# A two-layer gated cross-attention block: the first keys go from SBUF to their blocks, staging moves behind the row loads, and the step times are set anew

**Profile.** How to read it: one execution, slowest core, us unless ns; L and a number is a source line. 1 busy time by engine, 2 the same in 40 slices (tenths; PEclk the granted TensorE clock), 3 DMA queues, 4 the chain that set the end, 5 groups by cost and what they waited for, 6 DMA issues and landing times.

```text
span 686.6 us, 11049 instructions
## 1 busy us (share of the span) xinstructions
PE 595.2 (87%) x3664; PEld 467.9 (68%) x3664; DVE 470.5 (69%) x1153; ACT 444.2 (65%) x827; POOL 246.0 (36%) x511
## 2 busy tenths in 40 slices
PE   0441798889999999999999999999999999999886
PEld 0221476667787877777777878777777777777665
DVE  4431667676877778686868688786868686867453
ACT  2311646758676767667676867676776768678851
POOL 4302334443433425152434343351525242431220
PEclk9985889999999999999999999999999999999999
DMA  8342404000000000000000000000000000000000
GB/s 271 110 70 61 187 16 102 16 9 14 14 15 14 9 17 17 16 17 15 16 17 16 14 15 17 14 8 17 17 7 11 7 11 7 10 7 7 3 8 16
DMA packets 24135, 21.19 MB, mean 31 GB/s; under 512 B 9888, under 2 KB 23120, under 8 KB 23120
## 3 DMA queue, kind: packets, MB, share of 16 engines
q1 hardware_dynamic: 21632, 13.27, 7.6%
q0 software_dynamic: 1888, 4.87, 2.4%
q10 hardware_dynamic: 560, 2.36, 1.0%
HBM read 12.80 MB, written 5.24 MB: 26 GB/s over the span
## 4 chain that ended last, share of the span: by engine, by line
PE 69%; ACT 10%; SPq 6%; DVE 5%; issue 5%; DMA 3%; POOL 1%; DVEq 0%
PE bank L647 14%; PE bank L650 13%; PE bank L655 12%; PE bank L689 7%; PE bank L649 7%; PE bank L730 7%; PE bank L721 4%; SPq L311 3%; ACT pt L564 2%; DVE work L1001 2%; PE bank L718 2%; PE bank L801 1%; PE bank L719 1%; ACT work L589 1%; ACT qt L557 1%
## 5 line engine op out<-in xcount | busy, mean ns | idle before, releaser
L564 ACT ACTIVATE pt<-bank 128x512 f32<-128x512 f32 x192 | 107.7, 607 | 18.4 <-PE bank L721 14.6
L957 DVE TENSOR_REDUCE q<-bank 128x4 f32<-128x512 f32 x128 | 85.2, 687 | 20.6 <-PE bank L689 18.3
L647 PE MATMUL bank<-w_r,at_hi 128*128 128x352 f32 x256 | 88.5, 346 | 7.5 <-DVE ht_lo L1089 6.3
L612 ACT ACTIVATE ht_hi<-bank 128x512 fp32r<-128x512 f32 (+1 forms) x96 | 51.2, 550 | 59.5 <-PE bank L655 59.5
L650 PE MATMUL bank<-w_r,at_lo 128*128 128x352 f32 x256 | 82.6, 324 | 0.0
L1001 DVE SCALAR_TENSOR_TENSOR work<-bank,cw,work 128x176 f32<-128x176 f32 x128 | 45.4, 396 | 48.7 <-PE bank L650 24.0
L435 POOL TENSOR_SCALAR lose<-lose 128x256 bf16<-128x256 bf16 x32 | 15.0, 469 | 162.4 <-DVE lose L1017 161.3
L1089 DVE TENSOR_TENSOR ht_lo<-bank,ht_hi 128x512 fp32r<-128x512 f32 (+1 forms) x96 | 57.5, 613 | 10.4 <-ACT ht_hi L612 9.8
L957 DVE TENSOR_REDUCE q0b<-bank 128x4 f32<-128x512 f32 x64 | 42.5, 687 | 28.1 <-PE bank L689 28.1
L647 PEld LDWEIGHTS bank<-w_r,at_hi 128*128 128x128 f32 x256 | 48.4, 189 | 17.1 <-issue 12.4
L655 PE MATMUL bank<-ident,work 128*128 128x128 f32 x336 | 51.2, 278 | 6.3 <-DVE work L1001 3.0
(11 more groups left out here) (159 smaller groups left out, 1607.9 us busy)
## 6 DMA issues: line engine op xcount, KB each, us to landing
w_r<-in_w POOLq DMA_DIRECT2D x1, 3168.0 KB, 12.2
x<-in_x SPq DMA_DIRECT2D x16, 128.0 KB, 2.1
work<-in_w_up ACTq DMA_DIRECT2D x2, 1024.0 KB, 7.1
k<-kd SPq DMA_DIRECT2D x128, 12.0 KB
out<-y SPq DMA_DIRECT2D x16, 128.0 KB, 1.7
w_r<-in_w POOLq DMA_DIRECT2D x1, 1536.0 KB, 6.9
kd0a<-down_hi SPq DMA_DIRECT2D x8, 128.0 KB, 5.8
k0a<-kd0a SPq DMA_DIRECT2D x64, 16.0 KB, 1.7
```

Of the source, the lines that this page charges most:

```text
L564: act.activation(pt[:, g, :], PV[g % 2][:, :], ACT.Exp, scale=float(HD[L]) ** -0.5)\
L612: act.activation(ht_hi[:, 4 * t:4 * t + cols // P, :], DOWN[b][:, 0:cols].rearrange("p (k t) -> p k t", t=P), ACT.Copy)\
L647: pe.matmul(o, a_hi, w_hi, start=first, stop=False, skip_group_check=free)
L957: dve.tensor_reduce(o, QK[(1 + m) % 2][:, :].rearrange("p (g t) -> p g t", t=T), AX.X, ALU.max, negate=True).then_inc(S["a_r"], step)
```

**Starting point.**

| | us |
|---|---|
| median of 3 runs (lowest, highest) | 687.39 (686.73, 689.52) |
| profiled execution, its own time | 688.91 |
| its span in the profile | 686.6 |
| TensorE busy | 595.2 (87%) |
| VectorE, ScalarE, GpSimd busy | 470.5, 444.2, 246.0 |
| chain of waits: TensorE, ScalarE, SP's queue, VectorE | 69%, 10%, 6%, 5% |

**Reference program.**

```
x = x + tanh(g_xattn[0]) * (attention0(layernorm(x), ctx) @ Wc.T + bc)   # 16 heads in 4 groups, head size 16
x = x + tanh(g_ffn[0])   * ffn0(layernorm(x))                            # silu(gate)*up, keep 2 of each 4, down; inner size 1024
x = x + tanh(g_xattn[1]) * attention1(layernorm(x), ctx)                 # 32 heads in 8 groups, head size 8
x = x + tanh(g_ffn[1])   * experts(layernorm(x))                         # 8 experts, the best 2 weighted, and a shared one; inner size 176
```

**Change tried.**

- **DRAM staging.** Instead of three arrays in the arrangement of the blocks there are two, `kd_h` (rounded) and `kd_l` (low part), in that of the keys, each written with one transfer. The reloads pick the rows: 12 transfers per sequence for layer 0 (before 8), 24 for layer 1 (before 8).
- **First keys.** The load of the keys is cut in two: the columns of sequences 0 and 1 (`HEAD`, 256 of 2048) first, on SP; the rest on ScalarE's queue, ahead of the up weights. ScalarE and VectorE round and split the head first and the rest in steps of their own (`round_keys`, `split_keys`). The blocks of sequences 0 and 1 are filled by transfers from `kh` and `kl` in SBUF: sequence 0's rounded keys by SP, its low part by ScalarE's queue, behind the up weights; sequence 1's by SP, after the rows of sequence 1 and the values of both.
- **Order on SP.** Staging (`stage_keys`, with the down weights) stands behind the loop's first turn, so after the row load of sequence 2; the loads for layer 1 (`first_keys_1`) behind the third turn.
- **Constants.** What only layer 1 needs (`late_constants`, `one_hot_1`) and what VectorE and ScalarE prepared ahead of all steps (`prepare`) become steps in the sorted order; GpSimd zeroes `k0a`. New waits (`c_late`, `c_k1`, `c_vec` at sequence 0's sum) go with it.
- **Step times.** All of `TIMES` is set anew, and the single parts have their times there; the expert load `load_w13` is planned at 2689 instead of 40000, `load_w2` at 69069 instead of 80000, `split_down` at 37520 instead of 60000. TensorE's two rows of layer 0 below stand for the rest.

The diff, cut to its core (lines that only moved and removed blocks, which stand in the kernel above, are left out):

```diff
...
+kd_h = nc.dram_tensor("kd_h", (C, B * T), F32, kind="Internal").ap()
+kd_l = nc.dram_tensor("kd_l", (C, B * T), F32, kind="Internal").ap()
...
     "PE": {
-        (0, 0): [-652, 2407, 2457, 7356, 10110],
-        (1, 0): [16966, 19161, 19321, 19974, 19975, 24712, 27137, 29584, 32100],
+        (0, 0): [552, 3643, 3644, 9256, 11102],
+        (1, 0): [17028, 19036, 19037, 21365, 22218, 24774, 27257, 31031, 33671],
...
+        (0, 0): [-8697, -884, 3887],
+        "one_hot_1": [-3033],
+        "late_constants": [22429],
+        "load_w13": [2689],
+        "load_w2": [69069],
...
+        "prepare": [3345],
+        "round_keys": [7537],
+        "round_up": [12214],
+        "round_down": [34130],
...
+        "prepare": [-5456],
+        "split_keys": [13319],
+        "split_up": [17363],
+        "split_down": [37520],
...
+    steps += [(TIMES[name][part.__name__][0], -1, 0, part()) for part in once]
...
+HEAD = 2 * T
...
-    sp.dma_start(kt_raw, ctx_t).then_inc(S["ld_kt"], 16)
+    def load_x(i, s):
+        sp.dma_start(x0[s][:, :], x[i]).then_inc(ld_x[s], 16)
+    def load_ct(i, s):
+        sp.dma_start(ct[s][:, :], ctx_kv[i]).then_inc(ld_ct[s], 16)
+    def load_cl(i, s):
+        sp.dma_start(cl[s][:, :], ctx_kv[i]).then_inc(ld_cl[s], 16)
+    def load_k0(i, s, hi, lo):
+        cols = slice(T * i, T * (i + 1))
+        for g in range(G0):
+            rows = slice(HD0 * g, HD0 * (g + 1))
+            for r in (BLK * g, BLK * g + HD0) if hi is not None else ():
+                sp.dma_start(k0a[s][r:r + HD0, g, :].bitcast(F32), hi[rows, cols]).then_inc(ld_k0[s], 16)
+            if lo is not None:
+                sp.dma_start(k0b[s][BLK * g:BLK * g + HD0, g, :].bitcast(F32), lo[rows, cols])\
+                    .then_inc(ld_k0[s], 16)
+    def load_k1(i, s):
+        cols = slice(T * i, T * (i + 1))
+        for g in range(G1):
+            rows = slice(HD1 * g, HD1 * (g + 1))
+            for a, part in enumerate((kd_h, kd_h, kd_l)):
+                r = BLK * (g % 4) + HD1 * a
+                sp.dma_start(k1[s][r:r + HD1, g, :].bitcast(F32), part[rows, cols]).then_inc(ld_k1[s], 16)
+    sp.dma_start(kt_raw[:, 0:HEAD], ctx_t[:, 0:HEAD]).then_inc(S["ld_kt"], 16)
+    load_x(0, 0)
...
+    sp.wait_ge(S["c_mem"], 9)
     sp.wait_ge(S["c_kh"], 1)
...
+    load_k0(0, 0, kh.bitcast(F32), None)
+    load_x(1, 1)
+    load_ct(0, 0)
+    load_ct(1, 1)
     sp.wait_ge(S["c_kl"], 1)
...
+    sp.wait_ge(S["c_oh"], 2)
+    load_k0(1, 1, kh.bitcast(F32), kl.bitcast(F32))
+    def stage_keys():
+        sp.wait_ge(S["c_kh"], 2)
+        sp.dma_start(kd_h, kh.bitcast(F32)).then_inc(S["scratch"], 16)
+        sp.wait_ge(S["c_kl"], 2)
+        sp.dma_start(kd_l, kl.bitcast(F32)).then_inc(S["scratch"], 16)
+        sp.dma_start(down_raw, w_down.rearrange("(k p) n -> p k n", p=P)).then_inc(S["ld_down"], 16)
+        sp.wait_ge(S["scratch"], 16 * 2)
+    def first_keys_1():
+        for s in range(2):
+            load_cl(s, s)
+        sp.wait_ge(S["c_k1"], 2)
+        for s in range(2):
+            load_k1(s, s)
...
+            load_ct(i + 2, i % 2)
...
-            (load_k0 if L == 0 else load_k1)(i + 2, i % 2)
+            if L == 0:
+                load_k0(i + 2, i % 2, kd_h, kd_l)
+            else:
+                load_k1(i + 2, i % 2)
...
+        if t == 0:
+            stage_keys()
+        if t == 2:
+            first_keys_1()
...
     pool.memset(ident[:, :], 0.0).then_inc(S["c_mem"], 1)
+    pool.memset(pt[:, 0, :], 0.0).then_inc(S["c_mem"], 1)
+    pool.memset(q0a[:, :, :, :], 0.0).then_inc(S["c_mem"], 1)
     pool.memset(neg_half[:, :], -0.5).then_inc(S["c_mem"], 1)
...
+    pool.wait_ge(S["c_mem"], 2)
     pool.affine_select(out=ident[:, :], in_=ident[:, :], compare_op=ALU.not_equal, fill=1.0,
                        base=0, pattern=[[-1, P]], channel_multiplier=1).then_inc(S["c_sel"], 1)
-    for half_, row in ((0, HD0), (2, 3 * HD1)):
+    def one_hot_rows(half_, row):
         v = pt[:, half_, :].rearrange("p (g t) -> p g t", g=4)
-        pool.affine_select(out=v, in_=v, compare_op=ALU.not_equal, fill=1.0, base=-row,
-                           pattern=[[-BLK, 4], [0, T]], channel_multiplier=1).then_inc(S["c_sel"], 1)
+        return pool.affine_select(out=v, in_=v, compare_op=ALU.not_equal, fill=1.0, base=-row,
+                                  pattern=[[-BLK, 4], [0, T]], channel_multiplier=1)
+    one_hot_rows(0, HD0).then_inc(S["c_sel"], 1)
+    for t in k0a:
+        pool.memset(t[:, :, :].bitcast(F32), 0.0).then_inc(S["c_mem"], 1)
+    pool.memset(q0b[:, :, :, :], 0.0).then_inc(S["c_mem"], 1)
+    for t in v0:
+        pool.memset(t[:, :, :], 0.0).then_inc(S["c_mem"], 1)
+    pool.wait_ge(S["c_mem"], 9)
     for t in v0:
         pool.memset(t[:, :, HD0:HD0 + 1], 1.0).then_inc(S["c_sel"], 1)
...
+    def one_hot_1():
+        pool.memset(pt[:, 2, :], 0.0).then_inc(S["c_mem"], 1)
+        pool.wait_ge(S["c_mem"], 10)
+        one_hot_rows(2, 3 * HD1).then_inc(S["c_sel"], 1)
+        yield
+    def late_constants():
...
+        pool.memset(q1[:, :, :, :], 0.0).then_inc(S["c_late"], 1)
+        pool.memset(w2_r[:, NT1 - 1, :].bitcast(F32), 0.0).then_inc(S["c_late"], 1)
+        for t in v1:
+            pool.memset(t[:, :, :], 0.0).then_inc(S["c_late"], 1)
+        pool.memset(half[:, :], 0.5).then_inc(S["c_late"], 1)
+        pool.memset(tie[:, :, :, :], 0.0).then_inc(S["c_late"], 1)
...
+            if i == 0:
+                pool.wait_ge(S["c_vec"], 1)
...
-    act.activation(kh, kt_raw, ACT.Copy).then_inc(S["c_kh"], 1)
+    act.activation(kh[:, 0:HEAD], kt_raw[:, 0:HEAD], ACT.Copy).then_inc(S["c_kh"], 1)
+    act.dma_start(kt_raw[:, HEAD:], ctx_t[:, HEAD:]).then_inc(S["ld_kt"], 16)
     for k in range(KT):
         act.dma_start(up_raw[k], w_up[k * P:(k + 1) * P, :]).then_inc(S["ld_up"], 16)
...
+    act.wait_ge(S["c_kl"], 1)
+    act.wait_ge(S["c_oh"], 1)
+    for g in range(G0):
+        act.dma_start(k0b[0][BLK * g:BLK * g + HD0, g, :].bitcast(F32),
+                      kl[HD0 * g:HD0 * (g + 1), 0:T].bitcast(F32)).then_inc(ld_k0[0], 16)
+    def prepare():
+        act.wait_ge(S["ld_small"], 16 * 5)
+        act.activation(tg[:, :], graw[:, :], ACT.Tanh).then_inc(S["c_tg"], 1)
+        act.activation(gate_hi, gate_raw[:, :, :], ACT.Copy).then_inc(S["c_hi"], 1)
+        act.wait_ge(S["ld_wc"], 16)
+        act.activation(wc_hi[:, :, :], wc_raw, ACT.Copy).then_inc(S["c_hi"], 1)
+        yield
+    def round_keys():
...
+        act.wait_ge(S["ld_kt"], 16 * 2)
+        act.activation(kh[:, HEAD:], kt_raw[:, HEAD:], ACT.Copy).then_inc(S["c_kh"], 1)
...
-        act.wait_ge(S["scratch_k1"], 16 * 3 * G1)
+        act.wait_ge(S["scratch"], 16 * 2)
+        for s in range(2):
+            act.wait_ge(ld_k0[s], 16 * 3 * G0)
...
-                pe.wait_ge((ld_k0 if L == 0 else ld_k1)[c], 16 * 8 * use(i))
+                pe.wait_ge((ld_k0 if L == 0 else ld_k1)[c], 16 * (3 * G[L]) * use(i))
...
+    dve.wait_ge(S["c_sel"], 2)
+    for s in range(2):
+        dve.tensor_copy(k0b[s][:, :, :], pt[:, 0, :].rearrange("p (g t) -> p g t", g=4)).then_inc(S["c_oh"], 1)
     dve.wait_ge(S["c_kh"], 1)
...
+    dve.tensor_tensor(kl[:, 0:HEAD], kt_raw[:, 0:HEAD], kh[:, 0:HEAD].bitcast(F32), ALU.subtract)\
+       .then_inc(S["c_kl"], 1)
+    def prepare():
...
+    def split_keys():
+        dve.wait_ge(S["c_kh"], 2)
+        dve.tensor_tensor(kl[:, HEAD:], kt_raw[:, HEAD:], kh[:, HEAD:].bitcast(F32), ALU.subtract)\
+           .then_inc(S["c_kl"], 1)
...
```

More of the change, by code:

```diff
@@ L246, in merge @@
                     steps += [(SLOT * n + t, n, h, run) for t in TIMES[name][h, L]]
-            steps += [(t, -1, 0, run) for t, run in weights]
+            steps += [(TIMES[name][part.__name__][0], -1, 0, part()) for part in once]
             for *_, run in sorted(steps, key=lambda s: s[:3]):
@@ new lines, in late_constants @@
+            def late_constants():
[5 more added lines that the diff above has]
+                pool.memset(tie[:, :, :, :], 0.0).then_inc(S["c_late"], 1)
+                pool.wait_ge(S["c_late"], 6)
+                for t in v1:
+                    for r in range(2):
+                        pool.memset(t[:, 4 * r:4 * r + 4, ROW * r + HD1:ROW * r + HD1 + 1], 1.0)\
+                            .then_inc(S["c_late"], 1)
+                pool.affine_select(out=tie[:, 0], in_=tie[:, 0], compare_op=ALU.is_ge, fill=1.0,
+                                   base=0, pattern=[[-1, E], [1, E]], channel_multiplier=0).then_inc(S["c_late"], 1)
+                pool.affine_select(out=tie[:, 1], in_=tie[:, 1], compare_op=ALU.is_ge, fill=1.0,
+                                   base=0, pattern=[[1, E], [-1, E]], channel_multiplier=0).then_inc(S["c_late"], 1)
+                pool.wait_ge(S["c_late"], 12)
+                yield
@@ L893, in _ @@
-            for s in range(2):
-                one_hot = [pt[:, h, :].rearrange("p (g t) -> p g t", g=4) for h in (0, 2)]
```

(6 more changed lines are left out.)

139 lines of the change are left out of this document (45 added, 94 removed), and 28 rows, old and new, of the table TIMES.

**After the run.** New time over old: 0.9691, so faster.

The changed kernel took 666.61 us (median of 4 runs, 664.69 to 667.99) against 687.32 for the kernel before: ratio 0.9691, interval 0.9658 to 0.9724. In two later sessions, on two different chips, the same program took 670.84 and 670.80 us (ratios 0.9757 [0.9743, 0.9772] and 0.9762 [0.9747, 0.9777] to the kernel before in the same session). It is faster, by less than the 655 us forecast, and outside the range given (646 to 666).

A forecast was written before the change was run, and what follows sets the result against it. The middle was held to be bound by TensorE's own work, leaving the start's waits on SP's queue. Terms -12.0, +0.9, -19.0 and -2.0 sum to -32.1: 655 us against the median, range 646 to 666 (own range 648 to 662).

The forecast's parts named there:

- First scores: Start of the kernel: smaller head load and direct key copies move the first score product from 24.35 to 12.3, -12.0 us.
- rival B: At the start, the expert load holds sequence 1's rows and values (+5), or small copies take 7.3 us (+3.3): 660, chance 0.21.
- the bound of 15.6: Upper estimate for the first score product, in us: each small load takes 7.3 us, as beside the large expert load.
- Sequence 0's chain: First score to sequence 0's new residual rows: VectorE's split of the other keys adds 0.9 us to 18.7.
- The stall: Before sequence 2's statistics: VectorE's 19.0 us wait for the row load goes whole, as rows are issued earlier, -19.0 us.
- TensorE's clock: After the former idle time, from 66 to 74 us: the half-clock stretch can shrink, between 0 and -4, taken as -2.0 us.
- Keys for sequence 2: Staging and twelve key loads land at 36 us, wanted at 38.3: cost nothing, with 2.3 us of cover.
- layer 1's keys: Layer 1's first 48 key loads take 19 us on SP and are covered by 7 us: no cost.
- later units: Every later unit: more key loads, some 8.5 us more of SP in 37.3 us per pair, cost nothing.
- Other step times: All engines' remaining planned step times: a few neighbouring steps swapped per pair, taken as 0, with 4 us either way.

The follow-up runs named there:

- late-rounding kernel: Changed kernel with w_up issued behind sequence 0's query copy, expert load at 40000, w_up's rounding and split in later halves: 661.24 us (ratio 0.9618).

**Why the prediction was right or wrong.**

**First scores, -12.0: the step that failed.** The prediction counted the bytes ahead of the low copies on ScalarE's queue and took 12.3 us, "since it rests on bytes that have to move anyway"; for the high copies on SP it took 2.0 us each, and 7.3 at worst. Measured: -7.9 in one session, -0.9 and -0.7 in two. The query was not at fault: it was ready at 11.5, as forecast. Both kinds of copies were late. The low ones, behind w_up on their own queue, took 7.0 to 7.8 us in the first session and 8.3 to 12.6 in the second, the last in near 16 and 21; the queue had not begun at 4.3, it moved nothing from 4 to 6 us in the second session. The high ones on SP, beside w_up and then the expert load, took 5.2 to 7.9 and 7.2 to 14.3 us, the last in at 16.4 and 23.4, and for these TensorE waited. The two loads, taken one by one: first score at 23.5 with both, 18.33 with w_up alone, 12.60 with the expert load alone, 12.64 with neither. That 12.6 lies near the forecast's 12.3 is chance: with w_up gone from the queue the bytes that made up the 12.3 are gone too, and what comes last is a high copy of 3.6 us.

The row that showed it stood in the prediction: 10.3 us instead of 2.0 for a load beside a large one. It was given to rival B, for the expert load alone, and set aside since "these loads are issued before the expert load's data flow"; w_up, issued at 4.5 us, was not thought of as such a load, and the bound of 15.6 was too low for the same reason. Rival B named the mechanism, and its 5 us for the expert load were about right: 5.5 us between the two kernels without w_up in the way. What no rival had is w_up.

By the Trainium skill (DMA: Bandwidth & Descriptors, "Queues, rings and completion order") a DMA engine takes turns between its queues by packets. The trace agrees in part: 49, 46 and 46 packets of three queues from 16 to 18 us. At 69 to 1 it does not, though SP's copies had been issued by then. The prediction had read the rule as rows that "slip in at about 13 and cost nothing"; where the counts were equal, the queue of small packets had 12.5% of the time.

**Sequence 0's chain, +0.9.** +3.0, and +1.7 and +1.8. VectorE's split was counted and what it does to GpSimd was not: the step for the deviation took 1.90 us beside it instead of 0.23 in all three profiles, which is 1.67 us, and TensorE takes sequence 1's turn between sequence 0's products. The low query of sequence 1, 2.26 us beside the split of w_up, is no part of it, since it took as long in the kernel before. The second session, and before:
```profile
28.03 1.90 POOL L433 TENSOR_SCALAR a_ve<-a_mv 128x1 f32<-128x1 f32 x1 [2.37 <-DVE a_mv L1006]
...
30.83 2.26 POOL L401 TENSOR_TENSOR q0a<-a_xn,q0a 128x256 f32<-128x256 f32 x1 [1.08 <-ACT q0a L535]
```
In the late-rounding kernel, where the low query is alone (0.72 us) and the step still takes 1.90, the stretch is 18.67. Of the other 1.3 us in the first session about half are the last products ahead of the residual rows, 0.41 us each instead of 0.28: the granted clock had fallen to 0.50 at 35 us, ahead of them. The rest was not taken apart.

**The stall, -19.0.** Right in size (-19.1), wrong in part of its reason. The place of the row load by itself is worth nothing: put behind the staging again, no wait came back. What is left is that the 24 staging writes and the 16 first loads for layer 1 no longer stand ahead of it; that is by exclusion, no run puts these back.

**TensorE's clock, -2.0.** Not had. It was to shrink with the idle time; the idle time went, and the granted clock still fell to 0.50, from 35 to 49 us instead of 47 to 71. TensorE was busy for 10.3 us of that, before for 5.5. By the products' lengths TensorE is at the slow level at the start as well (0.63 us for 128x512, until 37 us before and 32 after); the prediction went by the windows, which show 1.00 there. Only the sum of the stretch (-0.1 to -0.7) was measured.

**Keys for sequence 2, layer 1's keys, later units: nothing.** Right. No wait for any of these loads shows, and the pairs are 37.3 us apart.

**Other step times, 0.** Right within its bounds: the new ones cost 1.2 to 1.3 us beside the old in two other versions of the start.

The tail's +0.3 to +1.7 us was in no term; as the same program shows both, it is partly the spread from one profile to the next.

**What to carry to other kernels.**

Before a small load is moved forward on one queue, list what is in flight on all the others at that time: here its landing was set by the large loads beside it (7 to 14 us) more than by its own bytes (4 to 5 us without them), and a row that shows that once is a warning for every such pair. A load that is wanted late belongs behind the last small one that is wanted early, and the step that waits for it must move with it, or it stands in an in-order queue ahead of work that is ready. Repeat the unedited kernel in a second session before reading small edits against one profile of it, and compare the mean granted clock of two versions before a difference of 1 or 2 us is put down to an edit.

**What was not expected of the hardware.**

- The same program has its first score at 16.42, 23.50 or 23.64 us, and within a session its runs agree to 3.3 us or better.
- A GpSimd operation beside VectorE's splits: 6.39 us instead of 0.72, and a 128x1 one 1.90 beside one split and 6.30 beside three, instead of 0.23. The Trainium skill (SBUF — State Buffer, "SBUF: two separate sides") says that the two share ports under an exclusive lock; the traces agree, as the one of 6.39 us ends 0.6 us behind the last split.
- A granted clock of 1.00 in the first microseconds doesn't mean fast products: in the late-rounding kernel a 128x512 product takes 0.63 us at 19 us and 0.39 at 47, with 1.00 shown for both. 0.63 is its length at 0.50, and the trace has no clock record before 26 us.
